# Attention with a routed feed-forward layer on 8 cores: last four tiles routed together, item plan moved, rows rounded by ScalarE

**Profile.** How to read it: one execution, slowest core, us unless ns; L and a number is a source line. 1 busy time by engine, 2 the same in 40 slices (tenths; PEclk the granted TensorE clock), 3 DMA queues, 4 the chain that set the end, 5 groups by cost and what they waited for, 6 DMA issues and landing times. The chain is left out here.

```text
span 1783.6 us, 34784 instructions; the slowest of 8 cores (1709.1 to 1783.6 us)
## 1 busy us (share of the span) xinstructions
PE 1428.1 (80%) x11602; PEld 833.8 (47%) x11602; DVE 658.1 (37%) x1703; ACT 739.9 (41%) x976; POOL 423.0 (24%) x488
## 2 busy tenths in 40 slices
PE   1688988898799988999840589998999998788770
PEld 0333333333233323233220367787889986566550
DVE  0566476436624146432373142222222230000164
ACT  0045745686478876999600131111111112222224
POOL 1120032002200012100022611011000017778650
PEclk7999999999899999999965699999999999999995
DMA  9533133202210501100511619777778789777567
GB/s 177 90 43 42 19 78 60 36 13 60 66 25 1 96 23 57 43 1 1 95 49 64 166 37 156 127 133 125 138 142 128 124 157 228 139 128 125 130 184 259
DMA packets 93575, 167.98 MB, mean 94 GB/s; under 512 B 13408, under 2 KB 58344, under 8 KB 93280
## 3 DMA queue, kind: packets, MB, share of 16 engines
q0 software_dynamic: 43072, 113.04, 36.5%
q1 hardware_dynamic: 50336, 52.73, 9.9%
HBM read 215.29 MB, written 40.21 MB: 143 GB/s over the span
## 5 line engine op out<-in xcount | busy, mean ns | idle before, releaser
L1146 PE MATMUL pGU<-W,XT 128*128 x4524 | 553.6, 275 | 66.0 <-issue 65.3
L682 ACT ACTIVATE PT<-pS 128x1024 bf16<-128x1024 f32 x544 | 525.5, 1050 | 192.8 <-PE pS L538 189.3
L1146 PEld LDWEIGHTS pGU<-W,XT 128*128 128x128 bf16 x4524 | 429.0, 98 | 162.1 <-issue 111.2
L558 PE MATMUL pAV<-PT,Vs 128*64 128x512 bf16 (+3 forms) x1280 | 227.4, 376 | 30.8 <-DVE PT L720 11.9
L538 PE MATMUL pS<-QZ,KT 64*128 64x512 bf16 (+3 forms) x1280 | 217.3, 358 | 25.5 <-ACT PT L682 19.8
L563 PE MATMUL pSum<-PT,ones 128*64 128x512 bf16 (+3 forms) x1280 | 216.2, 357 | 0.0
L1228 ACT ACTIVATE sG<-pGU 128x512 bf16<-128x512 f32 x110 | 64.5, 586 | 341.0 <-PE pGU L1146 334.0
L1089 POOL DMA_INDIRECT ybuf<-ys,dest x156 | 155.9, 1000 | 79.9 <-ACT ys L1243 42.7
L538 PEld LDWEIGHTS pS<-QZ,KT 64*128 64x128 bf16 x1280 | 60.7, 93 | 220.2 <-issue 213.5
L599 PE MATMUL side<-wv_sb,xT 128*128 128x512 bf16 x512 | 134.4, 399 | 32.2 <-DVE kk L871 20.8
L1243 ACT ACTIVATE ys<-pGU,wslot 128x256 bf16<-128x256 f32 x156 | 70.8, 474 | 197.7 <-PE pGU L1146 158.9
(11 more groups left out here) (182 smaller groups left out, 1247.5 us busy)
## 6 DMA issues: line engine op xcount, KB each, us to landing
W<-w_gu POOLq DMA_DIRECT2D x88, 512.0 KB, 17.9
W<-w_dn POOLq DMA_DIRECT2D x32, 512.0 KB
xT<-x_t POOLq DMA_DIRECT2D x32, 256.0 KB, 3.9
xy<-xq SPq DMA_DIRECT2D x16, 512.0 KB, 3.9
out_q<-og SPq DMA_DIRECT2D x16, 512.0 KB, 3.3
hsp<-hT SPq DMA_DIRECT2D x63, 128.0 KB
XT<-hsp SPq DMA_DIRECT2D x9, 896.0 KB, 30.3
xP<-xp_t POOLq DMA_DIRECT2D x16, 256.0 KB, 4.4
```

What stands on the lines that cost most here:

```text
L558: ins = te.matmul(pAV[64 * i:64 * i + 64, qo:qo + w], V[:, kc, p + 8 * i, :], PT[n % NP][:, 512 * i + po:512 * i + po + w], start=(s == 0) ...
L682: s.activation(PT[n % NP][:], pS[n % 2][:], AF.Exp, bias=0.0, scale=SCALE).then_inc(expd, 1)
L1146: return te.add_instruction(mybir.InstMatmult(name=nc.get_next_instruction_name(), start_tensor_calc=first, stop_tensor_calc=final, tile_s ...
```

**Old kernel.**

| what | before |
|---|---|
| three runs | 1811.55, 1806.39, 1766.31 us |
| profiled execution | 1785.36 us, span of its slowest core (3) 1783.6 us |
| spans of the 8 cores | 1709.1 to 1783.6 us |
| busy: PE, DVE, ACT, POOL | 80%, 37%, 41%, 24% of the span |
| 840 to 876 us: PE busy, granted clock | 34.66 of 36 us, 1.00 |
| 876 to 964 us: PE, DVE, ACT busy, granted clock | 31.35, 50.33, 3.19 of 88 us, 0.62 |
| 964 to 973 us: PE, DVE busy | 0.17, 6.64 of 9 us |
| 973 to 1008 us: PE busy, granted clock, DMA | 11.57 of 35 us, 0.55, 181 GB/s |
| 1008 to 1080 us: PE busy, granted clock | 60.25 of 72 us, 0.96 |
| 1080 to 1500 us: PE busy, granted clock | 392.09 of 420 us, 0.98 |

**Computes.**

```python
def reference(x, W1_q, W2_q, W1_k, W2_k, W_v, b_v, W_o, b_o, w_router, w_gate, w_up, w_down):
    # x: (4, 4096, 1024); H = 16 heads; 8 experts, top 2, hidden 1408
    x_bigram = concat([x, x_prev])                       # previous token beside the token
    L_q = exterior(x_bigram @ W1_q, x_bigram @ W2_q)     # 6 numbers a head, unit length
    L_k = exterior(x @ W1_k, x @ W2_k)
    attn = softmax(causal(einsum('bqhc,bkhc->bhqk', L_q, L_k @ J6.T) * 6.0 ** -0.5))
    out = einsum('bhqk,bkhd->bqhd', attn, x @ W_v + b_v) @ W_o + b_o
    x = layernorm(x + out)
    scores = softmax(x @ w_router)
    topk_w, topk_idx = top_k(scores, 2)
    topk_w = topk_w / (sum(topk_w) + 1e-20)
    comb = zeros((T, 8)); comb[t, topk_idx] = topk_w
    h = silu(x @ w_gate[e]) * (x @ w_up[e])
    y = sum_e comb[:, e] * (h @ w_down[e])
    return layernorm(x + y)
```

**Patch.** For tiles 12 to 15 the logits are gathered in one array of four tiles, and softmax, choice, ranking and addresses are each done once for all four, after the last tile's router matmul; the eight scatters of these tiles follow. The plan of the items moves from the start of the second block to the end of the first, behind these addresses on VectorE; the count that it needs comes out of the ranking's matmuls. For these tiles ScalarE instead of VectorE rounds the normed rows to bf16. The row buffers go from three to four, the distance between the tiles' projections from 6 iterations to 5, and an iteration after the attention may hold two pieces of main work instead of one. The middle of `plan_items`, left out below, is the same sequence of instructions as before.

```diff
@@ -67,7 +67,7 @@
 LAG = 3
 NP = 5
 NX = 3
-NS = 3
+NS = 4
 PLOG = 24
 
...
@@ -119,8 +119,10 @@
         q.sort()
 
     def cap(t):
-        if t < PRE or t >= PRE + STEPS:
+        if t < PRE:
             return 1
+        if t >= PRE + STEPS:
+            return 2
         return 2 if locate(t - PRE)[0] == 0 else 1
 
...
@@ -182,14 +184,15 @@
             push(t + 9, "tl", qt)
         if kind == "tl":
             push(t + 2, "rt", i)
-        if kind == "rt":
+        if kind == "rt" and (i < 12 or i == 15):
             push(t + 1, "rx", i)
-            push(t + 4, "ch", i)
-            push(t + 7, "rk", i)
+            push(t + (4 if i < 12 else 1), "ch", i)
+            push(t + (7 if i < 12 else 2), "rk", i)
         if kind == "lo" and i + 3 < NSLOT:
             push(t + 2, "ab", i + 3)
         if kind == "rk":
-            push(t + 1, "sd", i)
+            for k in ((i,) if i < 12 else range(12, 16)):
+                push(t + 1, "sd", k)
 
...
-    chain(NG - 1, PRE + STEPS + 12, 6)
+    chain(NG - 1, PRE + STEPS + 12, 5)
...
+        planned = sem("planned")
+        F, o = F32, A_HR
+        PL = (at("tab", [128, NI, 12], I32, A_TAB), at("n_t", [128, NE], F, o), at("cmpk", [128, NE, 16], F, o + 64),
...
@@ -485,7 +516,7 @@
                             gq.wait_ge(side, SER["tl", i - 1] + 1)
                         gq.tensor_tensor(xlo_t[:], xy[i % 3][:], xsc[:, i % NS, 0:D], ALU.subtract).then_inc(xlo, 1)
                     if kind == "sd":
-                        gq.wait_ge(ranked, i + 1)
+                        gq.wait_ge(ranked, min(i, 12) + 1)
                         for k in range(2):
                             gq.indirect_dma_start(xdisp_h, bass.IndirectOffsetOnAxis(ap=ridx[:, i % NS, k:k + 1], axis=0),
                                                   xsc[:, i % NS, :].bitcast(I32), None, bounds_check=rows,
...
@@ -638,6 +669,23 @@
                                         skip_group_check=True)
                     ins.then_inc(side, 1)
                 elif kind == "rk":
+                    if i > 12:
+                        te.wait_ge(chosen, 13)
+                        te.wait_ge(ranked, 12)
+                        for t in range(4):
+                            te.matmul(side_ps[b][:, 8 * t:8 * t + 8], trib[:, 0:128], selb32[:, t, :], start=True, stop=False,
+                                      skip_group_check=True)
+                            for before in range(t):
+                                te.matmul(side_ps[b][:, 8 * t:8 * t + 8], trib[:, 128:256], selb32[:, before, :],
+                                          start=False, stop=False, skip_group_check=True)
+                            te.matmul(side_ps[b][:, 8 * t:8 * t + 8], trib[:, 128:256], maccb[:], start=False, stop=True,
+                                      skip_group_check=True)
+                        for t in range(4):
+                            te.matmul(side_ps[b][:, 32:40], trib[:, 128:256], selb32[:, t, :], start=(t == 0), stop=False,
+                                      skip_group_check=True)
+                        te.matmul(side_ps[b][:, 32:40], trib[:, 128:256], maccb[:], start=False, stop=True,
+                                  skip_group_check=True).then_inc(side, 1)
+                        return
                     te.wait_ge(chosen, i + 1)
...
@@ -697,8 +745,17 @@
                         s.drain()
                         s.activation(rstd1[:], rln1[:], AF.Exp, bias=0.0, scale=-0.5).then_inc(rstd, 1)
                     if kind == "rx":
-                        s.wait_ge(rmax, i + 1)
-                        s.activation(e8_t[:], lg_t[:, 0:8], AF.Exp, bias=nmx_t[:, 0:1], scale=1.0).then_inc(rexp, 1)
+                        if i < 12:
+                            s.wait_ge(rmax, i + 1)
+                            s.activation(e8_t[:], lg_t[:, 0:8], AF.Exp, bias=nmx_t[:, 0:1], scale=1.0).then_inc(rexp, 1)
+                        else:
+                            s.wait_ge(rmax, 13)
+                            s.activation(e32_t[:], s2t32_t[:], AF.Exp, bias=0.0, scale=1.0).then_inc(rexp, 1)
+                    if kind == "nm" and i >= 12:
+                        s.wait_ge(normed, i - 11)
+                        s.wait_ge(sent[i % NS], 32 * (i // NS))
+                        s.wait_ge(xf_out[i % NS], 16 * (i // NS))
+                        s.activation(xsc[:, i % NS, 0:D], xy[i % 3][:], AF.Copy).then_inc(xf, 1)
 
         @blk.vector
         def _(v):
...
@@ -803,6 +860,9 @@
                 v.drain()
                 y = xy[qt % 3]
                 v.wait_ge(rstd, qt + 1)
+                if qt >= 12:
+                    v.tensor_scalar(y[:], y[:], mv[:, 0:1], rstd1[:, 0:1], ALU.subtract, ALU.mult).then_inc(normed, 1)
+                    return
                 v.tensor_scalar(y[:], y[:], mv[:, 0:1], rstd1[:, 0:1], ALU.subtract, ALU.mult)
                 if qt >= NS:
                     v.wait_ge(sent[qt % NS], 32 * (qt // NS))
...
@@ -897,6 +957,16 @@
                     v.tensor_copy(xfT[i % 2][:].rearrange("p a b -> p (a b)"), side_bf[b]).then_inc(side_free, 1)
                 elif kind == "tl":
                     v.tensor_copy(xfTlo[:].rearrange("p a b -> p (a b)"), side_bf[b]).then_inc(side_free, 1)
+                elif kind == "rt" and i >= 12:
+                    v.tensor_copy(lg32_t[:, i - 12, :], side_ps[b][:, 0:16]).then_inc(side_free, 1)
+                    if i == 15:
+                        v.drain()
+                        v.tensor_tensor(scr32_t[:], lg32_t[:, :, 0:8], lg32_t[:, :, 8:16], ALU.add)
+                        v.drain()
+                        v.reduce_max(n4_t[:], scr32_t[:], axis=AX.X, negate=True)
+                        v.drain()
+                        v.tensor_tensor(s2t32_t[:], scr32_t[:], n4_t[:].unsqueeze(2).to_broadcast([128, 4, NE]),
+                                        ALU.add).then_inc(rmax, 1)
                 elif kind == "rt":
                     v.tensor_copy(lg_t[:], side_ps[b][:, 0:16]).then_inc(side_free, 1)
                     v.drain()
@@ -904,7 +974,112 @@
                     v.drain()
                     v.reduce_max(nmx_t[:], lg_t[:, 0:8], axis=AX.X, negate=True).then_inc(rmax, 1)
                 elif kind == "rk":
-                    place(i, side_ps[b][:, 0:8])
+                    if i < 12:
+                        place(i, side_ps[b][:, 0:8])
+                    else:
+                        place_last(side_ps[b])
+                        plan_items()
+
+            def choose_last():
+
+                v.drain()
+                v.wait_ge(rexp, NSLOT - 3)
+                v.reduce_sum(s4_t[:], e32_t[:], axis=AX.X)
+                v.drain()
+                v.reciprocal(n4_t[:], s4_t[:])
+                v.drain()
+                v.tensor_tensor(scr32_t[:], e32_t[:], n4_t[:].unsqueeze(2).to_broadcast([128, 4, NE]), ALU.mult)
+                v.drain()
+                for t in range(4):
+                    v.max(st32_t[:, t, :], scr32_t[:, t, :])
+                v.drain()
+                v.tensor_tensor(s4_t[:], st32_t[:, :, 0], st32_t[:, :, 1], ALU.add)
+                v.memset(st32_t[:, :, 2:8], -1.0e30)
+                v.drain()
+                for t in range(4):
+                    v.match_replace(s2t32_t[:, t, :], st32_t[:, t, :], scr32_t[:, t, :], -2.0e30)
+                v.tensor_scalar(s4_t[:], s4_t[:], 1.0, 1e-20, ALU.mult, ALU.add)
+                v.drain()
+                v.tensor_single_scalar(sel32[:], s2t32_t[:], -1.0e29, ALU.is_lt)
+                v.reciprocal(n4_t[:], s4_t[:])
+                v.drain()
+                v.tensor_copy(selb32[:], sel32[:])
+                v.tensor_tensor(comb32[:], sel32[:], scr32_t[:], ALU.mult)
+                v.drain().then_inc(chosen, 1)
+                v.tensor_tensor(comb32[:], comb32[:], n4_t[:].unsqueeze(2).to_broadcast([128, 4, NE]), ALU.mult)
+
+            def place_last(pb):
+                prank = pb[:, 0:32].rearrange("p (t e) -> p t e", t=4)
+                ebs = ctab[:, C_EB:C_EB + 8].unsqueeze(1).to_broadcast([128, 4, NE])
+                es = ctab[:, C_E:C_E + 8].unsqueeze(1).to_broadcast([128, 4, NE])
+                wide = lambda a: a.unsqueeze(2).to_broadcast([128, 4, NE])
+                v.tensor_tensor(ra32[:], prank, ebs, ALU.add)
+                v.tensor_copy(n_t[:], pb[:, 32:40])
+                v.drain().then_inc(side_free, 1)
+                v.tensor_scalar(rl32[:], ra32[:], -1.0, 32768.0, ALU.mult, ALU.add)
+                v.tensor_tensor(rh32[:], ra32[:], sel32[:], ALU.mult)
+                v.drain()
+                v.tensor_tensor(rl32[:], rl32[:], sel32[:], ALU.mult)
+                v.reduce_max(mx8[:, 1, :], rh32[:], axis=AX.X)
+                v.drain()
+                v.reduce_max(mx8[:, 0, :], rl32[:], axis=AX.X)
+                v.tensor_scalar(ridx[:, :, 1], mx8[:, 1, :], 1.0, None, ALU.subtract)
+                v.tensor_tensor(rh32[:], rh32[:], wide(mx8[:, 1, :]), ALU.is_equal)
```

(122 more changed lines are left out.)

**Forecast.** The prediction took one chain of dependent pieces between attention's end and the first gather as the bound; -16 + 7.5 - 8 = -16.5 us took 1806.4 us to 1790, with 1784 us likeliest and a range of 1746 to 1803 us.

**Outcome.** The kernel now needs 1.1% less time.

The changed kernel takes 0.9892 of the time of the kernel before, with a 95% interval of 0.9852 to 0.9932: 1.1% faster, some 19 us of 1778.6 (the interval: 12 to 26 us).

A forecast was written before the change was run, and what follows sets the result against it.

The forecast's parts named there:

- The chain bounds the stretch: Between end of attention and first gather only one chain of dependent pieces bounds the kernel; shortening it moves the whole expert stage.
- The plan leaves the path: From the second block's first instruction to the first gather: 8.7 us, of which some 0.7 remain, hidden behind the scatters; -8 us.
- Some 16 us less up to the addresses: Tail after attention: last statistics some 8 us earlier, stretch behind them some 10 shorter, joint choice and addresses 8 instead of 5.6.
- Eight scatters instead of two: Behind the joint addresses GpSimd issues eight scatters instead of two, one every 1.25 us, which adds 7.5 us.
- The sum: End of attention to first gather: -16 + 7.5 - 8 = -16.5 us, taking 1806.4 us to 1790, likeliest time 1784.
- the first term: The -16 us from earlier last statistics and a shorter stretch behind them, less the longer joint choice and addresses.
- The stall of 25 us: In the second block, transposes and first matmuls meet the gathers' burst; the 25.2 us stall moves with them, neither shorter nor gone.
- The stronger stall: Gathers starting with the block hit engines lacking first instructions; the stall grows by more than the chain gave, to about 1815 us.

**Why the prediction was right, and which of its steps were not.**

The kernel became 1.1% faster (ratio 0.9892, 0.9852 to 0.9932). The forecast was a small gain, -16.5 us, or 0.9%, from a shorter chain of dependent pieces between the end of attention and the first gather of the expert stage. The cause is that chain: as the mean of eight cores it went from 98.1 to 79.1 us, and 19.0 of 1778.6 us is as much as the measured difference (19 us, with an interval of 12 to 26). Built up one part at a time, the chain measured:

| kernel | end of attention to first gather | step |
|---|---|---|
| before | 98.1 us | |
| four row buffers alone | 96.2 us | -1.9 |
| and denser schedule, ScalarE's rounding | 90.1 us | -6.1 |
| and the plan moved ahead of the block's end | 82.7 us | -7.4 |
| and the joint routing: the change | 79.1 us | -3.6 |

Point by point:

- **The chain bounds the stretch, and what is saved on it reaches the end.** Right in the traces. Between attention and the expert stage TensorE was busy for 31 of 88 us. Up to the last item's transposes nearly nothing was given back: they came 82.1 us behind the first gather before and 83.0 after. The times bear this out less sharply than the traces. With the row buffers, the denser schedule and ScalarE's rounding alone the chain was 8.0 us shorter and the time the same (ratio 0.9999, 0.9960 to 1.0038, where 8.0 us would be 0.9955); with the plan moved as well it was 15.4 us shorter, and the ratio was 0.9938 (0.9894 to 0.9983) where 15.4 us would be 0.9913.
- **The plan leaves the path, 8 us.** Right. With the plan alone put back into the second block the chain took 88.2 us instead of 79.1, so its place is worth 9.1 us there, and 7.4 us when the routing stays tile by tile; from the end of the first block's last drain to the first gather it was 9.0 us before and 1.1 after. The reason given, that it hides behind the scatters, was too narrow: with only two scatters behind the last addresses it was hidden as well, since behind the last issue GpSimd waits 4.2 us for the landing and then runs a drain of 8.6 us before the next block can start.
- **Some 16 us less up to the addresses, by taking three choices and placements out of VectorE's order and the rounding to ScalarE.** The saving was larger and the reason partly wrong. The spacing of the last four tiles' statistics changed by -9.8 us, the stretch from there to the last choice by -12.9, and choice and addresses by +1.4, together -21.3. But the spacing is mostly the denser order: with tile-by-tile routing it was already 23.8 us instead of 30.6, and the joint routing made it 20.8. The forecast had no term for the two pieces per iteration and the shorter distance. The rounding was worth about 1.3 us. The joint routing itself shows in the stretch up to the last choice, 22.6 to 10.3 us.
- **Eight scatters instead of two cost 7.5 us.** The issue was nearly right, 8.2 us. A term was missing, the later landing: GpSimd saw the last scatter land 6.6 us behind its issue instead of 4.8. Between kernels that differ in the joint routing alone, the first gather came 4.5 us later behind the last issue with the plan in the second block, and 2.4 us later with the plan moved. So the joint routing saved 14 us on VectorE and paid 12 or 11 of them for scatters that could no longer start early; its net was 1.9 us with the plan in the second block and 3.6 us with the plan moved.
- **The sum.** -16 + 7.5 - 8 against -21.3 + 8.2 - 6.1 us, in which -6.1 is the plan's gain of 7.9 us less 1.8 us of later landing. An error of 5.3 us in the first term and one of 2.6 us the other way in the rest partly cancelled, which is luck. So is the time: 1784 us was forecast from a base of 1806.4 us and the median after came to 1785.9, but over fourteen runs the base was 1778.6 us, from which -16.5 us leads to 1762.
- **The stall of 25 us in the first chunk moves with the gathers and ends when they have drained.** It stayed, 24 us, but not on every core: in every trace one die has it and the other not. With the gathers held to 8 ahead its longest wait fell from 23.9 to 8.3 us, which bears out that it ends with the gathers; yet on that die the time from the first gather to the last item's transposes got only 7 us shorter (95.8 to 88.8 us), so the gathers' end is not all of it.
- **The stronger stall as the way to a slower end.** It did not come: from the first gather to the last item's transposes the stalled cores took 95.5 us before (mean of four) and 95.8 after, though the gathers now start with the block.

**What to carry to other kernels.**

A sequence joined for several tiles is charged for everything that used to start early behind each tile: count the issue of the held-back transfers, and their landing as a burst, before counting the saved instructions. A computation whose inputs are ready before a block ends belongs in front of that end, because the landing of the last transfer and GpSimd's closing drain are free time for it: together they took 13.4 us before the change and 15.3 after it. When several parts change at once, a right sum proves none of its terms; building the change up one part at a time gave each of them a measured size.

**What the runs showed of the hardware.**

- **A block that ends in a drain of 8.6 us on GpSimd.** After the last scatter's data had moved, no engine and no DMA engine was busy for some 10 us before the next block's first instruction: 954 to 964 us before, about 938 to 948 us after. In all eight traces and on all eight cores GpSimd's drain at the end of the first block took 8.643 us and began when its last wait for a scatter was over; the other engines' took at most 0.61 us. The one at the end of the second block took 10.5 to 13.1 us. What makes it so long, and whether a kernel without the boundary between the blocks would save it, no run shows.
- **One die of a chip stalls, the other does not.** Two windows of the kernel before, 984 to 1008 us, in which both cores gather at similar rates; the first line is core 3, with 6.3 us of matmuls:

```profile
984.00:1008.00 24.00, 6.32 (x36) 3.34 (x33) 0.30 (x1) 1.18 (x2) 15.43 (x16) 0.57 0.78 186
```

  and this is core 4, with 21.9:

```profile
984.00:1008.00 24.00, 21.85 (x260) 19.15 (x258) 10.87 (x26) 9.39 (x12) 18.24 (x19) 1.00 0.83 204
```

  Four variants run on one chip all had the longer stretch from the first gather to the last item's transposes on die 1, two others run on another chip both on die 0, with the routing tile by tile on either chip. The slowest core was on that die in 13 of the changed kernel's fourteen runs, so the stall stands in nearly every measured time. In this window the instruction queues moved no packet on core 3 and three on core 4 (8: two, 14: one). The lines of core 4:

```profile
q0 software_dynamic: 1391, 4.60, 78.6%
q8 instruction: 2, 0.03, 0.7%
q14 instruction: 1, 0.01, 0.1%
```

  The Trainium skill, in "Runtime: NRT & Kernel Launch", section "Instruction fetch mechanics", states that each engine streams its instructions in blocks through a DMA queue of its own. The packets agree with such queues. In the changed kernel the first instruction packet behind the first gather came 35.5 to 37.1 us after it on the four stalled cores, as the stall ended, and after 17.8 to 18.9 us on the other four; with gathers at most 8 ahead it came after 20.6 to 23.5 us on the stalled cores. Against that, before the change a packet moved on every core some 11 us after the first gather, and on two of the four stalled cores another one at 19 and 28 us, while the stall lasted. A fetch that is slow beside the burst of gathers would fit most of this; no run isolated it, and why only one die suffers stays open.
